# Attention on eight cores: maxima products four at a time, a ring of three score banks, evenly spaced weighted sums

### Which function is being tuned?

```python
scores = jnp.einsum('bhqd,bhkd->bhqk', q, k) / jnp.sqrt(jnp.float32(d_k))
scores = scores + _spatial_bias_matrix(spatial_bias, H, W)[None, None]   # by |dh| + |dw| of the two tokens
attn = jax.nn.softmax(scores, axis=-1)
ctx = jnp.einsum('bhqk,bhkd->bhqd', attn, v)
out = ctx.transpose(0, 2, 1, 3).reshape(B, S, d_model) @ wo + bo
resid = out + x_seq                                                       # then a layer norm
```

### What was edited?

The maxima's products are issued in every second slot, four of them, with four banks, and the score ring has three banks. VectorE takes its maxima in the same slots, four in a row. A weighted sum is issued in every odd slot from the third on, one at a time. The order of the units in a group of three key tiles is shifted a little (a `by_vector` unit can now be the second of its slot), and the context is copied a slot earlier.

```diff
-        EB, AB, CB = 0, 4, 7
-        RING, MAXIMA = 4, 3
+        EB, AB, CB = 0, 3, 7
+        RING, MAXIMA = 3, 4
...
-        THREE_TILES = [(0, 0), (0, 1), (1, 0), (0, 2), (0, 3), (1, 3), (1, 1), (2, 0), (2, 1), (2, 2), (1, 2), (2, 3)]
+        THREE_TILES = [(0, 0), (0, 1), (1, 0), (0, 2), (0, 3), (1, 1), (1, 3), (2, 0), (2, 1), (1, 2), (2, 2), (2, 3)]
...
         def weighed_at(s):
 
             n, i = divmod(s, NP)
-            if i == 0 and n >= 1:
-                return [(n - 1, 22), (n - 1, 23)]
-            if i == 2 and n >= 1:
-                return [(n - 1, 24)]
-            if 0 <= n < N and i >= 5:
-                three = i // 6 * 3
-                if i % 6 == 5 and i < 42:
-                    return [(n, three)]
-                if i % 6 == 1:
-                    return [(n, three - 2), (n, three - 1)]
-                if i == 45:
-                    return [(n, 21)]
+            if i in (0, 1) and n >= 1:
+                return [(n - 1, 23 + i)]
+            if 0 <= n < N and i >= 3 and i % 2:
+                return [(n, (i - 3) // 2)]
             return []
...
-                if mp < N * NP:
-                    for mu in (2 * mp, 2 * mp + 1):
+                if mp % 2 == 0 and mp < N * NP:
+                    for mu in range(2 * mp, 2 * mp + 4):
                         max_unit(mu)
...
-                if n >= 1 and i == 3:
+                if n >= 1 and i == 2:
                     copy_context(n - 1)
...
-                if 0 <= s < N * NP and by_vector(2 * s):
-                    add_bias(2 * s)
-                if mp < N * NP:
-                    maximum(2 * mp)
-                    maximum(2 * mp + 1)
-                    if (mp + 1) % NP == 0:
-                        join(mp // NP)
+                for unit in (2 * s, 2 * s + 1):
+                    if 0 <= s < N * NP and by_vector(unit):
+                        add_bias(unit)
+                if mp % 2 == 0 and mp < N * NP:
+                    for pair in (mp, mp + 1):
+                        maximum(2 * pair)
+                        maximum(2 * pair + 1)
+                        if (pair + 1) % NP == 0:
+                            join(pair // NP)
```

More of the change, by code:

```diff
@@ L971, in _ @@
                 if s < 0:
-                    for mu in (2 * (s + AHEAD), 2 * (s + AHEAD) + 1):
-                        max_unit(mu)
+                    if s % 2 == 0:
+                        for mu in range(2 * (s + AHEAD), 2 * (s + AHEAD) + 4):
+                            max_unit(mu)
                 elif n < N:
```

### Where does the old version spend its time?

One profiled execution on the slowest core, in us unless ns is written; L12 is line 12 of the kernel. 1 busy time (PEld: TensorE's weight loads), 2 busy tenths in 40 slices (PEclk: granted clock), 3 DMA queues, 4 the chain that ended last, 5 costly groups with the idle time before them and its releaser, 6 DMA issues.

```text
span 1454.1 us, 29027 instructions; the slowest of 8 cores (1450.3 to 1454.9 us)
## 1 busy us (share of the span) xinstructions
PE 1351.7 (93%) x10180; PEld 504.1 (35%) x10180; DVE 1046.4 (72%) x3369; ACT 760.8 (52%) x1560; POOL 103.5 (7%) x105
## 2 busy tenths in 40 slices
PE   6797769999999999999999999999999999999995
PEld 3343413333333333333333333334333333333332
DVE  1453687787787878878787788787887888878323
ACT  1222234056666565656656565655556565565663
POOL 0011056000000000000000000000101010010101
PEclk9898875599999999999999999999999999999998
DMA  7824044000000000000000000000000000000000
GB/s 159 171 47 95 12 141 135 10 1 2 8 8 8 8 8 8 2 15 1 11 5 8 8 8 9 3 12 2 15 8 14 9 7 15 1 11 5 15 1 13
DMA packets 33607, 37.08 MB, mean 25 GB/s; under 512 B 8353, under 2 KB 30518, under 8 KB 33334
## 3 DMA queue, kind: packets, MB, share of 16 engines
q1 hardware_dynamic: 32710, 33.50, 9.7%
q10 hardware_dynamic: 752, 1.74, 0.6%
HBM read 26.63 MB, written 8.58 MB: 24 GB/s over the span
## 4 chain that ended last, share of the span: by engine, by line
PE 67%; issue 9%; DVE 6%; ACT 5%; POOL 0%; ACTq 0%; DVEq 0%; POOLq 0%
PE l_ps L852 32%; PE l_ps L928 20%; PE l_ps L870 11%; ACT branch_rows L1044 3%; DVE l_ps L1094 3%; ACT qs L1031 1%; DVE partial L1084 1%; PE l_ps L941 1%; DVE summed L1084 1%; PE l_ps L944 1%; PE l_ps L957 1%; PE l_ps L961 1%; PE l_ps L958 0%; DVE x_t_sb L1211 0%; PE l_ps L946 0%
## 5 line engine op out<-in xcount | busy, mean ns | idle before, releaser
L1044 ACT ACTIVATE branch_rows<-l_ps 128x448 f32<-128x448 f32 x1372 | 659.5, 543 | 451.6 <-DVE l_ps L1094 264.9
L1084 DVE CUSTOM_DVE_ANT_0 summed<-l_ps,pair_bias 128x448 f16<-128x448 f32 x1176 | 680.5, 620 | 179.9 <-PE l_ps L870 179.9
L852 PE MATMUL l_ps<-qs,ks 128*64 128x448 f16 x2744 | 377.9, 353 | 0.0
L852 PE MATMUL l_ps<-bias,id 128*64 128x448 f16 x2300 | 354.1, 367 | 25.5 <-ACT branch_rows L1044 15.1
L928 PE MATMUL l_ps<-branch_rows,v 128*32 128x448 f32 x2800 | 312.2, 547 | 0.0
L870 PE MATMUL l_ps<-ks,qs 64*128 64x448 f16 x1176 | 267.9, 375 | 10.6 <-DVE partial L1084 6.5
L852 PEld LDWEIGHTS l_ps<-bias,id 128*64 128x64 f16 x2300 | 95.2, 107 | 295.2 <-issue 142.7
L852 PEld LDWEIGHTS l_ps<-qs,ks 128*64 128x64 f16 x2744 | 159.7, 110 | 84.4 <-issue 0.4
L1094 DVE TENSOR_TENSOR l_ps<-l_ps,middle_bias 128x448 f32<-128x448 f32 x222 | 139.4, 628 | 40.6 <-PE l_ps L852 40.4
L870 PEld LDWEIGHTS l_ps<-ks,qs 64*128 64x128 f16 x1176 | 74.2, 93 | 258.6 <-DVE partial L1084 140.9
L1084 DVE CUSTOM_DVE_ANT_0 summed<-l_ps,edge_bias 128x448 f16<-128x448 f32 x196 | 114.2, 620 | 33.4 <-PE l_ps L852 33.2
(11 more groups left out here) (119 smaller groups left out, 530.7 us busy)
## 6 DMA issues: line engine op xcount, KB each, us to landing
stacks_scratch<-ctx SPq DMA_DIRECT2D x28, 224.0 KB, 2.5
near<-planes_scratch SPq DMA_DIRECT2D x64, 78.0 KB
qs<-stacks_scratch SPq DMA_DIRECT2D x28, 112.0 KB, 2.7
recip<-inverse_scratch SPq DMA_DIRECT2D x52, 56.0 KB, 1.9
samples<-in_z_h SPq DMA_DIRECT2D x2, 784.0 KB, 11.0
samples<-in_z_w SPq DMA_DIRECT2D x2, 784.0 KB, 18.8
mlp_t<-in_mlp_h_t SPq DMA_DIRECT2D x1, 1568.0 KB, 23.0
x_t_sb<-in_x_t SPq DMA_DIRECT2D x1, 1568.0 KB, 25.5
```

The source lines that it names most:

```text
L852: last = nc.tensor.matmul(ps[h * BT:(h + 1) * BT, bank, 0:CH], lhs(part, h), rhs(part, h), start=start, stop=True, skip_group_check=not start)
L1044: nc.scalar.activation(p[unit % PB][:], ps[:, bank_of(unit), 0:CH], ACT.Exp).then_inc(exp_done, 1)
L1084: nc.vector.tensor_tensor_reduce(summed[unit % 2][:], ps[:, AB + unit % MAXIMA, 0:CH], bias.rearrange("p s t -> p (s t)"), 1.0, LOWEST, AL ...
```

### What were the times without the change?

| what | value |
|---|---|
| time, median of 3 runs | 1460.11 us |
| profiled execution, its own time | 1457.0 us |
| its span on the slowest core | 1454.9 us |
| TensorE matmul (PE) busy | 1351.7 us, 93% |
| VectorE (DVE) busy | 1046.4 us, 72% |
| ScalarE (ACT) busy | 760.8 us, 52% |
| granted TensorE clock, 300 to 1400 us | 1.00 |

### Faster or slower?

Slower: a run takes 2.6% more time than it did.

The changed kernel takes 1498.88 us in the median against 1461.45 us before: ratio 1.0256, 95% interval 1.0214 to 1.0299. It is slower by 37 us.

The account below looks back on a forecast made before the run. TensorE, almost without pause in attention, was taken as the bound: -40 net saving, +67 and +38 score-bank waits, +5 side products make +70, less 35 for older waits. Predicted 1495 us, between 1435 and 1535.

Parts of the forecast that it names:

- the ring of three: Attention stage: with three score banks a unit's bank needs the exponential of three units back, so TensorE waits.
- The saving of four maxima products at a time: TensorE in attention: four maxima products together save about 0.2 us per two slots, some 65 us over 343 pairs.
- the net of 40: TensorE's gain in attention, some 40 us, after the saving on maxima products and the loss from spaced sums.
- single weighted sums: Attention: spaced sums make 25 groups of 17, so 8 x 14 x 0.14 = 16 us are lost.
- The wait after a slot of scores alone: Odd tiles: the bank is wanted before its exponential ends, 0.4 us lost in each of 7 x 24 slots, 67 us.
- The addition behind four maxima: Even tiles: VectorE's bias addition stands behind four maxima, TensorE waits 1.6 us per such group, 0.5 before: 38 us.
- The side products: Attention stage: the side products lose perhaps 5 us under the changed order.
- The deduction of 35 us for older waits: 35 us taken off because part of the new waits replaces waits of before and DVE's waits on banks.
- The way to a faster kernel: If exponentials and additions stay hidden in the longer maxima slots, only the saving is left: 1420 us.

### Why the prediction came close, and which of its terms were off

The kernel became 37 us slower because its score ring went from four PSUM banks to three, in an order of work that has slots too short, and additions too late, for three. TensorE then waits for ScalarE's exponentials, 96.3 us in all where it was 15.1 before. Two runs show it as the main cause. In the changed order (with every fourth maxima product left out of both kernels, which saves no time: three take 0.48 us, four 0.49), one score bank more took the time from about 1499 to 1400.7 us. In the old order, three score banks and nothing else took it from 1459 to 1564.2 us.

The forecast, 1495 us with that cause, came 4 us under the 1498.88 measured. Its cause was right, and so was the sign of each main term, but the nearness of the number is in part luck, since two errors cancel. The forecast put the ring of three at 110 us (67 for slots of scores alone, 38 for late additions, 5 for side products), and the one bank cost 98. It put what speaks for the new order at 75 us (40 of saving, 35 taken off for older waits), and the new order with four score banks took 58 us less than the kernel before, start included. Term by term:

**The saving of four maxima products at a time (forecast 65 us) held in its steps; the net of 40 was loosely made.** In the changed kernel four query-key products take 0.38 us from start to start when bias products of the same form follow, and 0.47 when maxima products follow; four of these take 0.49, where two took 0.29. So four maxima products cost 0.58 to 0.59 us in one slot and 0.78 in two, 0.19 less, 65 us over 343 times. The Trainium skill says in "TensorEngine Tiling (Array Packing)", under Key Properties, that a change of the tiling mode drains TensorE; the trace agrees, at about 0.1 us for each change. The forecast takes off 16 us for single weighted sums, and 65 less 16 is 49, not 40. It had no term for the sums in the even tiles, which now stand in slots without maxima products and bring a change of form of their own: 0.47 us instead of 0.38 ahead of the sum, in 24 slots of 7 tiles, 15 us by estimate. That leaves 34. No run measures this net by itself.

**The wait after a slot of scores alone (forecast 0.4 us in each of 7 x 24 slots, 67 us) was right in mechanism and in size.** A bias product came 0.61 us after the one ahead of it, and not 0.20. In the odd tiles one more score bank saved 9.3 us each, 56 us in the six that have maxima. The last tile is the seventh of the forecast: it has no maxima products, but between two slots with a sum there is still one of scores alone. It was forecast 9.6 us longer by this wait, took 72.1 us where it had taken 61.9, and 63.1 with four score banks. Against the kernel before, the six other odd tiles rose by 3.4 us only, since the saving and the vanished waits of the old order come off.

**The addition behind four maxima (forecast 38 us) was right in mechanism and too large in size.** VectorE adds a bias only when four maxima are done, and once in a group of six slots TensorE loses 1.4 us (forecast 1.6). The old order lost 0.7 there (forecast 0.5). The difference is 0.7 us and not 1.1, which over 7 x 5 groups makes 25 us, an estimate from single groups. With VectorE's maxima two in every slot, the even tiles fell by 5.7 us each. That edit alone gained only 9 us from the first context copy to the end, because the odd tiles rose by 4.2 us each: the maxima banks then came free too late for the next four products.

**The side products (forecast 5 us lost) lost nothing that shows.** TensorE's waits for the bank of the side product whose rows ScalarE casts into `qs` fell from 10.2 us to 1.8.

**The deduction of 35 us for older waits was a round number without a row behind it.** Part of it is real: the old order's 0.7 us in each group and the 10.2 us just named are such waits. No run isolates the rest.

**The start had no term.** Before the first copy of a context the changed kernel was faster, by some 13 us on a middle core, and with it rose the granted clock of the stretch from 230 to 290 us: 0.50 on all cores before, 0.61 to 0.75 after. From there to the end it was 50 us slower, on every core. The measured 37 us are about the sum of the two.

**The way to a faster kernel (forecast 1420 us if the exponentials and additions stay hidden)** came near by number only. With the sums apart from the maxima and VectorE working two by two the kernel took 1424.5 us, 34 less than before. But TensorE still waited 27.1 us for exponentials, and the last tile was 11 us longer than before, so the condition was not met. What made up for it were 27 us in the twelve tiles ahead of it, old waits included, and 15 us in the start, for which the forecast had no term.

### What carries over to other kernels?

When a bank is taken from one ring for another, find the shortest stretch of TensorE's work between two uses of a bank, and set it against the whole chain that frees it (product, addition by VectorE behind whatever stands in its queue, exponential). The average load tells nothing of that: ScalarE was busy 52% of the span in both kernels, and TensorE's waits for it went from 15.1 to 96.3 us. Where the number of slots in a tile is odd (49 here), "every second slot" falls on other slots in every other tile, so two schedules that take turns in one tile pile up in the next: place both by the same running slot number. And two edits can be worth more together than the sum of each: moving the sums and taking VectorE's maxima two by two gained 16 and 9 us alone from the first context copy to the end, and 67 together.

### What did the runs show of the hardware?

A wait between matmuls can hide in busy time. With VectorE's maxima two by two, four maxima products of which some waited for a bank showed 1.03 us of busy time and no idle time, with 0.55 us as the normal figure. In the same way the wait after a slot of scores alone shows 0.26 us of idle where the distance from start to start says 0.41. Distances between starts are what to count with.

Two matmuls that each use 64 of the 128 rows run side by side when they use different halves. From start to the start of what followed, one or two maxima products took 0.29 us, three 0.48 and four 0.49. Leaving out every fourth maxima product (392 of the 10180 matmuls) changed no tile's time by more than 0.11 us, since the third ran on without its partner.

A change of matmul form costs about 0.1 us: 0.47 us instead of 0.38 for four query-key products when maxima products or a weighted sum follow.
